# Values copied in another order on VectorE, then put on keys by SBUF-to-SBUF transfers, with row stores and Q chunks in another order

## The chip, the cores and the metric

The kernel runs on one core of a Trainium2 chip. Its engines take their instructions in order, each from its own queue, and wait for one another with semaphores: PE (TensorE, matmuls), DVE (VectorE), ACT (ScalarE), POOL (GpSimd) and SP (SyncE, which here only issues DMAs). ACT and POOL issue DMAs too. The metric is the device time of one execution in microseconds (us), the median of several runs; a change is called faster or slower when it moves the time by more than 2%.

## The reference

Two residual layers over x, which holds 128 sequences of 32 rows of 256 numbers. The first multiplies each sequence by a matrix that its condition selects; the second is attention with grouped heads, on a paged cache of keys and values.

```python
x = x + einsum('bct,bcd->bdt', x, weights[cond])          # 128 x 32 x 256
q, k, v = x @ Wq.T, x @ Wk.T, x @ Wv.T                    # 8 heads of q, 4 of k and v, 32 wide
q, k = rope(rms(q) * (1 + q_scale), pos), rope(rms(k) * (1 + k_scale), pos)
k_blocks[blk, :, off, :], v_blocks[blk, :, off, :] = k, v  # new rows into the pages
k_all, v_all = k_blocks[block_tables], v_blocks[block_tables]
scores = q @ k_all / 16, only where pos - 128 < kpos <= pos
x = x + (softmax(scores) @ v_all) @ Wo.T
```

pos runs over 32 rows from each sequence's kv_len. Two sequences may share a page, so every new row must be in its page before any page is read.

## The kernel before

A **tile** is 4 sequences, that is 128 rows (32 tiles, NT). A window of 128 keys and 32 new rows touches at most 11 pages of 16 keys (SLOTS); a page is a row of 2048 numbers, ordered head group, offset, channel. A **pair** of tiles (g) has its pages in one gather of 128 partitions, 16 slots for each of 8 sequences, of which 11 are used.

*The first 176 us.* PE and ACT form layer 0 and the projections of keys and values tile by tile (layer0, project_kv, keep_x1, keep_kv). DVE finds which pages are written and by whom, rotates the keys in five chunks (rope_keys) and POOL stores each tile's new rows to the DRAM tensor new_rows (put_rows, 32 indirect DMAs). When all rows are out, SP and ACT read them back page by page (read_back: three transfers of keys, three of values, 1 MB each), DVE merges them into the pages that get_base fetched (lay_back), and SP and ACT store the merged pages (upd). POOL then gathers pages: gather_cache takes a pair's pages from the cache, gather_new lays the merged pages over them and waits for the first to have landed. Meanwhile Q is projected, and DVE rotates it in 8 chunks of 4 tiles (rotate_q), each with a square and a root on ACT (square_q, root_q).

*The attention.* Each tile has two half stages j (two sequences each). PE in half stage j: attend(j-4), score(j), turn_v(j-1), turn_p(j-2), and project_o once a tile. Score adds the mask and the keys' product in PSUM; DVE takes the least of it (lowest_of, L727), ACT the exponentials (exps), PE turns them (turn_p) and ACT copies them out (keep_p).

*Values before.* A pair's values come as slots on partitions. DVE transposes 32 by 32 blocks (turn, into VT, two halves of 1024 columns for each pair, as for keys), PE transposes them once more into the PSUM bank V_PS (turn_v, L1067, four for each half stage), and ACT copies that out as VR (keep_v, L909), with keys on partitions, as attend (L1080) needs.

*What sets the order.* Everything is written out by hand: the queues are what the code emits. On POOL the attention is one loop over n, which makes tile n+2 ready:

```python
if n >= 2: gather_new(...)                     # of the pages asked for two n ago
wait kt_set (even n) or vt_set (odd n)
gather_cache(...)                              # keys at even n, values at odd n
scale_q(n + 2)                                 # L430
mask(n + 2)                                    # L440, 441, 443; waits for scored >= 2n + 2
```

The mask is needed by PE's score of tile n+2 (mask_set). In the rows below L415 is gather_cache, L425 gather_new, L377 w_diag, L384 get_base, L392 put_rows, L697 lay_back, L677 to L688 rotate_q, L719 turn, L1038 and L1046 score, L1058 turn_p, L593 a compare in the search for written pages. The whole of the code that the diff touches follows.

## Time and profile before

| | |
|---|---|
| Three runs | 434.51, 434.88, 442.21 us; median 434.88 |
| The profiled execution | 434.47 us, of which the profile's span is 432.6 us |
| Busy in the span | PE 342.9 us (79%), DVE 345.5 (80%), ACT 270.9 (63%), POOL 222.6 (51%) |
| Granted PE clock | mean 0.898 of full speed; half speed from about 112 to 205 us, but for some 7 us |
| Attention | from about 174 us to the end |

The profile is of one execution. The span runs from its first to its last instruction; the execution's own time is 1.9 us more. Busy time is the time in which an engine's instructions ran; on PE they are pipelined. The chain that ended last is followed back from the last instruction to what released each step, and lies to 56% on PE.

### The profile page before, as it was taken

How to read it: one execution, taken by the hardware profiler on the slowest of the kernel's cores; microseconds unless marked ns; L12 is line 12 of the kernel's file. 1: busy time of each engine (PE TensorE's matmuls, PEld its weight loads, DVE VectorE, ACT ScalarE, POOL GpSimd, SP SyncE). 2: the span in 40 equal slices, each digit the busy share in tenths (PEclk: the TensorE clock that was granted, in tenths of full speed). 3: DMA queues.
4: the chain of work that ended last, by engine and by line, in shares of the span. 5: the costliest groups of instructions: out<-in, count | busy, mean ns of one | idle time of the engine just before them, and what ended most of it. 6: DMA issues, size and time to landing. Idle time of an engine off the chain costs nothing.

```text
span 432.6 us, 13047 instructions
## 1 busy us (share of the span) xinstructions
PE 342.9 (79%) x5032; PEld 261.8 (61%) x5032; DVE 345.5 (80%) x637; ACT 270.9 (63%) x869; POOL 222.6 (51%) x247
## 2 busy tenths in 40 slices
PE   0399989996041003599999999999999999999996
PEld 0177878875030001377777777777777777777774
DVE  3999976899225992866798999989898998989842
ACT  1357677645010120575788888888888887888882
POOL 1323388777800104544575767667575766756200
PEclk9999999999758555555999999999999999999998
DMA  5999396122599546322234342333334343342101
GB/s 172 270 428 323 114 379 240 50 78 78 156 290 354 185 175 230 124 72 70 78 105 141 101 133 85 114 126 118 118 89 132 100 128 99 104 143 68 48 25 38
DMA packets 39894, 63.61 MB, mean 147 GB/s; under 512 B 12827, under 2 KB 34235, under 8 KB 35424
## 3 DMA queue, kind: packets, MB, share of 16 engines
q0 software_dynamic: 11760, 33.16, 23.7%
q1 hardware_dynamic: 21376, 17.59, 13.0%
q10 hardware_dynamic: 6736, 12.58, 8.9%
q8 instruction: 12, 0.20, 0.2%
q14 instruction: 10, 0.08, 0.1%
HBM read 93.08 MB, written 21.50 MB: 265 GB/s over the span
## 4 chain that ended last, share of the span: by engine, by line
PE 56%; DVE 16%; DMA 10%; POOL 9%; issue 7%; SPq 1%; ACT 1%; POOLq 0%; DVEq 0%
PE bank L1080 16%; PE bank L1046 12%; PE bank L1058 8%; PE bank L1067 8%; PE bank L1090 8%; POOL new_rows L392 7%; DMA arena<-new_rows 5%; PE bank L1038 4%; DVE arena L697 2%; DMA arena<-in_v_blocks,ints 2%; POOL arena L384 1%; DMA arena<-updated_v,ints 1%; DMA consts<-in_consts 1%; DVE arena L594 1%; DVE arena L593 1%
## 5 line engine op out<-in xcount | busy, mean ns | idle before, releaser
L719 DVE STREAM_TRANSPOSE arena<-arena 128x1024 f32<-128x1024 f32 x64 | 120.8, 1890 | 9.5 <-DMA arena<-updated_v,ints 9.5
L896 ACT ACTIVATE arena<-bank,arena 128x176 f32<-128x176 f32 x256 | 99.7, 405 | 17.6 <-DVE arena L727 17.6
L727 DVE TENSOR_REDUCE arena<-bank 128x2 f32<-128x352 f32 x128 | 59.9, 507 | 29.6 <-PE bank L1046 29.6
L1080 PEld LDWEIGHTS bank<-arena 88*64 88x64 f32 x2048 | 67.2, 142 | 14.3 <-issue 10.8
L1080 PE MATMUL bank<-arena 88*64 88x32 f32 x2048 | 74.4, 227 | 0.8 <-DVE arena L742 0.2
L903 ACT ACTIVATE arena<-bank 88x512 f32<-88x512 f32 x128 | 69.0, 589 | 3.1 <-PE bank L1058 3.1
L440 POOL TENSOR_SCALAR arena<-consts,small 128x176 f32<-128x176 f32 x32 | 28.2, 881 | 67.9 <-PE bank L1046 67.8
L909 ACT ACTIVATE arena<-bank 88x512 f32<-88x512 f32 x64 | 38.0, 594 | 39.6 <-PE bank L1067 39.3
L1046 PE MATMUL bank<-arena 32*64 32x176 f32 x1024 | 57.2, 341 | 0.0
L896 ACT ACTIVATION_READ_ACCUMULATOR arena<-bank,arena 128x1 f32 x256 | 52.9, 207 | 0.0
L1067 PE MATMUL bank<-consts,arena 128*88 128x128 f32 x256 | 43.5, 296 | 7.8 <-DVE arena L719 7.7
L1038 PE MATMUL bank<-arena 32*128 32x352 bf16 x128 | 21.7, 334 | 35.1 <-DVE arena L719 33.7
L1024 PE MATMUL bank<-wq_t,q_rows 128*128 128x256 f32 x128 | 31.0, 403 | 21.5 <-ACT q_rows L855 21.4
L1058 PE MATMUL bank<-consts,arena 64*88 64x64 f32 x1024 | 43.7, 228 | 0.0
L392 POOL DMA_INDIRECT new_rows<-arena,ints x32 | 37.8, 1182 | 9.6 <-issue 9.6
L1024 PEld LDWEIGHTS bank<-wq_t,q_rows 128*128 128x128 f32 x128 | 25.4, 202 | 26.8 <-ACT q_rows L855 23.0
L1058 PEld LDWEIGHTS bank<-consts,arena 64*88 64x88 f32 x1024 | 33.8, 125 | 12.7 <-issue 12.7
L1046 PEld LDWEIGHTS bank<-arena 32*64 32x64 f32 x1024 | 34.3, 140 | 11.9 <-issue 11.2
L1067 PEld LDWEIGHTS bank<-consts,arena 128*88 128x88 f32 x256 | 25.9, 128 | 25.4 <-issue 16.8
L1090 PE MATMUL bank<-wo_t,arena 128*128 128x256 f32 x128 | 36.8, 411 | 1.3 <-DVE arena L754 1.3
L954 PE MATMUL bank<-arena,q_rows 128*128 128x256 f32 x128 | 33.7, 388 | 0.0
L697 DVE COPY_PREDICATED arena<-bank,arena 128x2048 f32<-128x2048 int32 x6 | 14.2, 2409 | 20.3 <-DMA arena<-new_rows 20.3
(137 smaller groups left out, 530.2 us busy)
## 6 DMA issues: line engine op xcount, KB each, us to landing
x_res<-in_x SPq DMA_DIRECT2D x4, 1024.0 KB, 8.5
out<-arena SPq DMA_DIRECT2D x32, 128.0 KB, 1.7
arena<-new_rows SPq DMA_DIRECT2D x3, 1024.0 KB, 15.4
arena<-new_rows ACTq DMA_DIRECT2D x3, 1024.0 KB, 18.2
updated_k<-arena SPq DMA_DIRECT2D x3, 1024.0 KB, 9.8
updated_v<-arena ACTq DMA_DIRECT2D x3, 1024.0 KB, 6.1
consts<-in_consts SPq DMA_DIRECT2D x1, 885.5 KB, 5.0
l_rows<-q_rows SPq DMA_DIRECT2D x1, 512.0 KB, 3.0
```

What stands on the lines that cost most here:

```text
L392: pool.indirect_dma_start(new_rows, bass.IndirectOffsetOnAxis(row_idx[:, j:j + 1], 0), ROW[:, j, :], None, bounds_check=NW * BLOCK - 1, oo ...
L719: dve.transpose(turned[p][:, cols].rearrange("p (g k o) -> p g o k", g=G // 2, o=BLOCK), buf[p][:, cols].rearrange("p (g o d) -> p g o d", ...
L727: ins = dve.tensor_reduce(NMAX[m][:, 2 * r:2 * r + 2], S_PS[2 * c_ + r][:, 0:2 * KEYS].rearrange("p (y k) -> p y k", k=KEYS), AX.X, ALU.min)
L896: ins = act.activation(PR[c_][:, u, :], S_PS[2 * c_ + r][:, KEYS * y:KEYS * (y + 1)], ACT.Exp, bias=NMAX[m][:, u:u + 1], scale=-1.0, accum ...
L903: ins = act.activation(PT[m % 4][0:CH, 512 * x:512 * (x + 1)], P_PS[x][0:CH, :], ACT.Copy)
L1024: ins = pe.matmul(PS[2 + j % 4][:, 0:D], XT[j][:, P * half:P * (half + 1)], WQ_T[:, D * half:D * (half + 1)], start=(half == 0), stop=(hal ...
L1038: pe.matmul(S_PS[2 * c_ + r][:, 0:2 * KEYS].rearrange("p (y k) -> p y k", k=KEYS), REPEAT[rows, :], MASK[n2][rows, :].unsqueeze(1).to_broa ...
L1046: ins = pe.matmul(S_PS[2 * c_ + r][64 * x:64 * (x + 1), KEYS * y:KEYS * (y + 1)], QT[n2][rows, 64 * g:64 * (g + 1)], keys_of(KT[p], g, n2) ...
L1058: ins = pe.transpose(P_PS[x][0:CH, at_:at_ + 64], PR[m % 2][rows, u, CH * ch:CH * (ch + 1)], ident[rows, 64 * x:64 * (x + 1)])
L1067: ins = pe.transpose(V_PS[0:CH, P * (2 * x + ch):P * (2 * x + ch + 1)], keys_of(VT[p], 2 * y + x, n2)[:, CH * ch:CH * (ch + 1)], ident)
L1080: ins = pe.matmul(O_PS[c_][64 * x:64 * (x + 1), 64 * y + HD * r:64 * y + HD * (r + 1)], PT[m % 4][0:CH, at_:at_ + 64], VR[n2][0:CH, from_: ...
L1090: ins = pe.matmul(Y_PS, AT[b2][:, P * y:P * (y + 1)], WO_T[:, D * y:D * (y + 1)], start=(y == 0), stop=(y == 1))
```

## The change

*Values.* turn for values, turn_v and keep_v are gone. Instead DVE copies a pair's values into one of two buffers V_LAID, in the order offset, half page, group, channel (lay_v, two copies of 1024 columns for each pair, written by halves of the page's offsets), and SP issues 8 transfers for each pair that put each slot's row of 2048 numbers on 8 partitions of VR (spread, SBUF to SBUF, 88 partitions of 1 KB each). The keys' order changes to match: halves of a page's offsets come first, and the constant dist, KT and the reading of KT in score follow.

*Waits.* PE's wait for p_kept moves from after the score to before its last matmul; attend waits for v_spread. SP stores the output with spreads between.

*POOL's loop.* Both gather_new of a pair now stand at odd n, one behind the other, and the gather of values at the end of even n.

*Setup.* rope_keys(0) now precedes the search for pages (the loop over BACK) on DVE, its root comes at tile 12 instead of 18, and POOL's first seven row stores and two of three get_base stand among the w_diag. The values' read-back is asked for by ACT after the second read-back of keys and after root_q(4), not at once.

*Q chunks.* 6 chunks of 4 tiles ahead of the attention and 4 of 2 tiles inside its first four tiles, instead of 8 ahead.

The diff, cut to its core:

```diff
-        Q_FIRST = 5
+        Q_PARTS = tuple((j, j + 4) for j in range(0, 24, 4)) + tuple((j, j + 2) for j in range(24, NT, 2))
+        Q_FIRST, Q_AHEAD, QC = 4, 6, len(Q_PARTS)
+            def spread(g, p):
+                sp.wait_ge(v_laid, 2 * g + 2)
+                if not isinstance(g, int) or g >= 2:
+                    sp.wait_ge(summed_o, 4 * g - 4)
                 for b2 in range(2):
+                    for rg in range(TPS):
+                        first = T * rg + PADDED * b2
+                        to = 1024 * b2 + 2 * P * rg
+                        sp.dma_start(VR[p][0:CH, to:to + 2 * P], V_LAID[p][first:first + SLOTS, :]).then_inc(v_spread[p][b2], 16)
+            with sp.Fori(1, NG // 2) as i:
+                for p in range(2):
+                    spread(2 * i + p, p)
+                    store(4 * i + 2 * p - 3, 1)
+                    store(4 * i + 2 * p - 2, 0)
...
+                if n % 2 == 0 and g < NG:
+                    pool.wait_ge(kt_set, n + 2)
+                    gather_cache(g, *keys[:3])
+                if n % 2 == 1 and g < NG:
+                    gather_new(g, KG, k_in, upd[0])
+                    gather_new(g, VG, v_in, upd[1])
                 pool.wait_ge(qt_set, n + 1)
                 scale_q(n + 2)
                 mask(n + 2)
+                if n % 2 == 0 and g < NG:
+                    pool.wait_ge(v_laid, n + 2)
+                    gather_cache(g, *values[:3])
...
+            def lay_v(g, p, half):
+                dve.wait_ge(v_in[p], 16 * (g - p) + 32)
+                if not isinstance(g, int) or g >= 2:
+                    for b2 in range(2):
+                        dve.wait_ge(v_spread[p][b2], 32 * (g - p))
+                dve.tensor_copy(V_LAID[p].rearrange("p (o c g d) -> p c o g d", o=OFFS, c=2, d=HD)[:, half, :, :, :],
+                               VG[p].rearrange("p (g o d) -> p o g d", g=G, d=HD)[:, OFFS * half:OFFS * (half + 1), :, :]).then_inc(v_laid, 1)
...
-                    if more:
-                        turn(*turn_args, c_)
+                    if more and c_ == 0:
+                        turn(KG, KT, k_in, kt_set, g + 1, 1 - p, b2)
...
+                    if not loop and 1 <= n <= 2:
+                        lay_v(n - 1, n - 1, c_)
+                    elif b2 == 1 and (loop or n + 1 < NT):
+                        lay_v(g + 1, 1 - p, c_)
             for n in range(4):
                 stage(n, n, 0)
+                rotate_q(Q_AHEAD + n)
...
-                if n == Q_FIRST:
-                    act.wait_ge(rows_out, 16 * NT)
+                if n == Q_FIRST + 1:
+                    act.wait_ge(rows_back[0][ORDER[1]], 16)
                     for j in ORDER:
                         act.dma_start(*read_back(j, 1)).then_inc(rows_back[1][j], 16)
...
-                    exps(j, m)
-                    keep_v(j, m)
+                if not loop and j % 2 == 1 and j // 2 + Q_AHEAD < QC:
+                    n = j // 2 + Q_AHEAD
+                    root_q(n)
...
-                    pe.wait_ge(v_kept, j - 2 if m % 2 == 0 else j - 3)
+                    if m % 2 == 0:
+                        pe.wait_ge(v_spread[1 - m // 4][m // 2 % 2], 64 * (i + m // 4))
                     attend((m - 4) % 8)
```

**POOL, two tiles of its attention loop, before** (L425 gather_new, L415 gather_cache, L430 scale_q, L440 to L443 the mask; k_in0 and v_in0 count what has landed of a pair's keys and values):

```order
L425 DMA arena<-updated_k,ints 128x2048 [waits k_in0]
L415 DMA arena<-in_k_blocks,ints 128x2048 [waits kt_set]
L430 TENSOR_TENSOR arena<-q_rows,rstd_q 128x256 [waits q_rstd,qt_set]
L440 TENSOR_SCALAR arena<-consts,small 128x176 [waits scored,mask_set]
L441 TENSOR_SCALAR arena<-consts,small 128x176
L443 TENSOR_TENSOR arena<-arena 128x176 [waits lower_set]
L425 DMA arena<-updated_v,ints 128x2048 [waits v_in0]
L415 DMA arena<-in_v_blocks,ints 128x2048 [waits vt_set]
L430 TENSOR_TENSOR arena<-q_rows,rstd_q 128x256 [waits q_rstd,qt_set]
L440 TENSOR_SCALAR arena<-consts,small 128x176 [waits scored,mask_set]
L441 TENSOR_SCALAR arena<-consts,small 128x176
L443 TENSOR_TENSOR arena<-arena 128x176 [waits lower_set]
```

The same place after (L461 gather_new, L451 gather_cache, L466 scale_q, L476 to L479 the mask):

```order
L451 DMA arena<-in_k_blocks,ints 128x2048 [waits kt_set]
L466 TENSOR_TENSOR arena<-q_rows,rstd_q 128x256 [waits q_rstd,qt_set]
L476 TENSOR_SCALAR arena<-consts,small 128x176 [waits scored,mask_set]
L477 TENSOR_SCALAR arena<-consts,small 128x176
L479 TENSOR_TENSOR arena<-arena 128x176 [waits lower_set]
L451 DMA arena<-in_v_blocks,ints 128x2048 [waits v_laid]
L461 DMA arena<-updated_k,ints 128x2048 [waits k_in1]
L461 DMA arena<-updated_v,ints 128x2048 [waits v_in1]
L466 TENSOR_TENSOR arena<-q_rows,rstd_q 128x256 [waits q_rstd,qt_set]
L476 TENSOR_SCALAR arena<-consts,small 128x176 [waits scored,mask_set]
L477 TENSOR_SCALAR arena<-consts,small 128x176
L479 TENSOR_TENSOR arena<-arena 128x176 [waits lower_set]
```

Before, gather_new of the values comes in the iteration after their gather_cache has had a scale and a mask of time; after, it stands two instructions behind it and waits for its landing (v_in1), with that tile's scale and mask behind it.

**DVE, the start of the attention, before** (L667 turn_q, L719 turn, L727 lowest_of, L733 the inverse of the sums):

```order
L667 STREAM_TRANSPOSE arena<-arena 128x256 [waits q_scaled]
L719 STREAM_TRANSPOSE arena<-arena 128x2x16x32 [waits k_in0] x2
L719 STREAM_TRANSPOSE arena<-arena 128x2x16x32 [waits v_in0]
L727 TENSOR_REDUCE arena<-bank 128x2 [waits scored]
L727 TENSOR_REDUCE arena<-bank 128x2
L667 STREAM_TRANSPOSE arena<-arena 128x256 [waits q_scaled]
L719 STREAM_TRANSPOSE arena<-arena 128x2x16x32 [waits v_in0]
L727 TENSOR_REDUCE arena<-bank 128x2 [waits scored]
L727 TENSOR_REDUCE arena<-bank 128x2
L719 STREAM_TRANSPOSE arena<-arena 128x2x16x32 [waits k_in1]
```

The same place after (L701 turn_q, L754 turn, L771 lowest_of, L713 to L724 rotate_q):

```order
L701 STREAM_TRANSPOSE arena<-arena 128x256 [waits q_scaled]
L754 STREAM_TRANSPOSE arena<-arena 128x4x8x32 [waits k_in0] x2
L754 STREAM_TRANSPOSE arena<-arena 128x4x8x32 [waits k_in1]
L771 TENSOR_REDUCE arena<-bank 128x2 [waits scored]
L771 TENSOR_REDUCE arena<-bank 128x2
L701 STREAM_TRANSPOSE arena<-arena 128x256 [waits q_scaled]
L771 TENSOR_REDUCE arena<-bank 128x2 [waits scored]
L771 TENSOR_REDUCE arena<-bank 128x2
L713 TENSOR_REDUCE small<-wq_t 128x16 [waits q_squared]
L714 TENSOR_TENSOR arena<-q_rows,arena 128x512
L716 TENSOR_TENSOR arena<-q_rows,arena 128x16x16 x2
```

Ahead of the first lowest_of stood a turn that waits for the first pair's values; now stands one that waits for the second pair's keys, and a chunk of Q is rotated between the first two tiles.

**ACT, the stores of merged values and the first exponentials, before** (L855 keep_q, L860 root_q, L865 square_q, L885 the stores, L896 exps):

```order
L855 ACTIVATE q_rows<-bank 128x256 [waits q_done] x4
L860 ACTIVATE small<-small,consts 128x32 [waits q_summed]
L865 ACTIVATE arena<-q_rows 128x1024 [waits q_kept,q_rstd]
L860 ACTIVATE small<-small,consts 128x32 [waits q_summed]
L885 DMA updated_v<-arena 128x2048 [waits laid] x3
L896 ACT_TABLE_LOAD
L896 ACTIVATE arena<-bank,arena 128x176 [waits lowest]
L896 ACTIVATE arena<-bank,arena 128x176 x3
```

The same place after (L909 root_q, L917 square_q, L937 the stores, L948 exps):

```order
L909 ACTIVATE small<-small,consts 128x32 [waits q_summed]
L917 ACTIVATE wq_t<-q_rows 128x512 [waits q_summed,q_kept]
L937 DMA updated_v<-arena 128x2048 [waits laid] x3
L948 ACT_TABLE_LOAD
L948 ACTIVATE arena<-bank,arena 128x176 [waits lowest]
L948 ACTIVATE arena<-bank,arena 128x176 x3
L948 ACTIVATE arena<-bank,arena 128x176 [waits lowest]
L948 ACTIVATE arena<-bank,arena 128x176 x3
L909 ACT_TABLE_LOAD
L909 ACTIVATE small<-small,consts 128x16 [waits q_summed]
L917 ACTIVATE wq_t<-q_rows 128x512 [waits q_summed,q_kept]
```

The stores stand behind one root and square as before, but of an earlier chunk; a root, with two loads of function tables around it, has moved between the exponentials, and keep_v is gone.

## Rows read from the trace of the kernel before

**Rows 1.** Busy time by engine (count), granted clock, DMA share, GB/s, in the loop.

```profile
300.00:320.00 20.00, 20.00 (x380) 15.02 (x378) 18.34 (x34) 17.26 (x63) 12.78 (x16) 1.00 0.38 115
```

**Rows 2.** Timeline of PE in one stage of the loop: start us, us, engine.

```profile
304.30 0.83 PE L1046 MATMUL bank<-arena 32*64 32x176 f32 x16
305.06 0.64 PE L1067 MATMUL bank<-consts,arena 128*88 128x128 f32 x4
305.62 0.65 PE L1058 MATMUL bank<-consts,arena 64*88 64x64 f32 x16
306.20 1.01 PE L1080 MATMUL bank<-arena 88*64 88x32 f32 x28
```

**Rows 3.** Timeline of POOL over one tile; idle time before it in brackets.

```profile
224.88 1.09 POOL L425 DMA_INDIRECT arena<-updated_k,ints  x1 [0.15 <-issue]
226.28 0.99 POOL L415 DMA_INDIRECT arena<-in_k_blocks,ints  x1 [0.30 <-issue]
227.29 0.63 POOL L430 TENSOR_TENSOR arena<-q_rows,rstd_q 128x256 f32<-128x256 f32 x1
229.83 0.88 POOL L440 TENSOR_SCALAR arena<-consts,small 128x176 f32<-128x176 f32 x1 [1.91 <-PE bank L1046]
...
231.66 0.56 POOL L443 TENSOR_TENSOR arena<-arena 128x176 bf16<-128x176 f32 x1
232.38 1.09 POOL L425 DMA_INDIRECT arena<-updated_v,ints  x1 [0.16 <-issue]
```

**Rows 4.** Gathers of pages, line 415, 220 to 400 us: issue to landing.

```profile
DMA to landing us min/median/max: 4.6/5.4/6.4
```

**Rows 5.** Timeline of POOL ahead of its first row store.

```profile
42.02 1.26 POOL L377 TENSOR_TENSOR arena<-arena,consts 128x512 f32<-128x512 f32 x1 [4.96 <-PE bank L949]
48.76 1.26 POOL L377 TENSOR_TENSOR arena<-arena,consts 128x512 f32<-128x512 f32 x1 [5.48 <-PE bank L949]
51.30 1.14 POOL L384 DMA_INDIRECT arena<-in_k_blocks,ints  x1 [1.27 <-DVE lhs_tok L622]
```

**Rows 6.** Chain that ended last, in order of time: start us, us, what.

```profile
110.73 2.41 DMA new_rows<-arena,ints
...
116.21 20.01 DMA arena<-new_rows
...
143.77 6.96 DVE arena L697 x3
150.74 1.10 DVE small L677
...
155.82 1.09 DVE small L677
156.94 3.93 DMA updated_v<-arena
161.66 6.58 DMA arena<-in_v_blocks,ints
169.08 5.19 DMA arena<-updated_v,ints
...
186.38 1.85 PE bank L1080 x32
```

**Rows 7.** Timeline of DVE while POOL computes (second row) and not (first).

```profile
41.14 0.42 DVE L593 TENSOR_SCALAR arena<-rows,small 128x384 f32<-128x384 f32 x1
...
42.08 1.42 DVE L593 TENSOR_SCALAR arena<-rows,small 128x384 f32<-128x384 f32 x1
```

**Rows 8.** DVE by line and shape: busy us, mean ns, idle before.

```profile
L719 DVE STREAM_TRANSPOSE arena<-arena 128x1024 f32<-128x1024 f32 x64 | 120.8, 1890 | 9.5 <-DMA arena<-updated_v,ints 9.5
L727 DVE TENSOR_REDUCE arena<-bank 128x2 f32<-128x352 f32 x128 | 59.9, 507 | 29.6 <-PE bank L1046 29.6
```

**Rows 9.** Timeline of ACT as the attention begins.

```profile
158.81 1.28 ACT L896 ACT_TABLE_LOAD   x1 [1.56 <-issue]
```

**Rows 10.** DMA issues by line, KB each, median us to landing.

```profile
out<-arena SPq DMA_DIRECT2D x32, 128.0 KB, 1.7
```

More of the change, by code:

```diff
@@ L588, in _ @@
                 dve.tensor_tensor(*part, ALU.mult).then_inc(tables_q, 1)
-            for s in range(BACK):
-                same = SAME[s % 2]
-                link(dve.tensor_scalar(same, ROWS, blk[:, s:s + 1], None, ALU.is_equal))
-                dve.tensor_tensor_reduce(out=SAME_W[s % 2], in0=same, in1=c("writer"), scale=1.0, scalar=0.0,
-                                         op0=ALU.mult, op1=ALU.max, accum_out=match[:, s:s + 1]).then_inc(dve_step, 1)
-                steps[0] += 1
-            dve.wait_ge(dve_step, steps[0])
@@ L655, in _ @@
+            dve.tensor_tensor(LHS_TOK.rearrange("p (s t) -> p s t", t=T), row_of[:, 0:T].unsqueeze(1).to_broadcast([P, TPS, T]),
+                              c("seq_in_tile").unsqueeze(2).to_broadcast([P, TPS, T]), ALU.mult).then_inc(lhs_tok_set, 1)
             dve.wait_ge(row_ps, 1)
             dve.tensor_copy(row_idx, PS[6][:, 128:128 + NT]).then_inc(row_set, 1)
+            for s in range(BACK):
+                same = SAME[s % 2]
+                link(dve.tensor_scalar(same, ROWS, blk[:, s:s + 1], None, ALU.is_equal))
+                dve.tensor_tensor_reduce(out=SAME_W[s % 2], in0=same, in1=c("writer"), scale=1.0, scalar=0.0,
+                                         op0=ALU.mult, op1=ALU.max, accum_out=match[:, s:s + 1]).then_inc(dve_step, 1)
+                steps[0] += 1
@@ L919, in _ @@
             for j in range(8):
-                stage(j, j)
-            with act.Fori(1, NT // 4) as i:
+                stage(j, j, j // 4)
+            with act.Fori(1, NT // 4 - 1) as i:
                 for m in range(8):
-                    stage(8 * i + m, m)
-            stage(NS, 0)
+                    stage(8 * i + m, m, 2 * i + m // 4)
+            for j in range(NS - 8, NS + 1):
+                stage(j, j % 8, j // 4)
         @block.tensor
```

240 lines of the change are left out of this document (119 added, 121 removed).

## Prediction

> **What bounds the kernel now.** I read the windows of the loop first. Between 300 and 320 us PE is busy 20.00 of 20 us at full clock, DVE 18.34, ACT 17.26, POOL 12.78 [rows 1]: PE alone has no slack. The timeline of PE says what a half stage is made of: score, turn_v, turn_p, attend, with starts at 304.30, 305.06, 305.62 and 306.20 [rows 2], so turn_v holds a slot of 0.56 us. The timeline of POOL gives the period: from one gather_new (224.88) to the next (232.38) one tile takes 7.50 us, a pair 15.0, and in it POOL stands 1.91 us for PE's score before it may write the mask [rows 3]. So POOL waits for PE, not PE for POOL. Last I followed the chain that ended last through the setup: the last row store (110.73, 2.41 us), the read-backs (to 136.2), the merging of values (to 150.7), two rotations of Q, the stores of merged values (156.94), the gather of values (161.66), gather_new (169.08, 5.19 us, so to 174.27), and the first attend at 186.38 [rows 6]. Before 174 us the path is that chain, after it PE. I cost the two apart.
>
> **The loop: what PE and DVE lose.** PE loses four turn_v in each pair: 4 x 0.56 = 2.3 us, so its work falls from 15.0 to 12.7. ACT loses the copies out of PSUM and was not the bound. On DVE a pair held 18.34 / 20 x 15.0 = 13.75 us; two turns go (2 x 1.89 [rows 8]) and two lay_v come. No copy of 1024 columns within SBUF stands in the trace. The nearest row is a compare of 384 columns at 0.42 us [rows 7]: by its columns a lay_v takes 1.12, and as a single overhead not under 0.42. The same compare took 1.42 while POOL was computing, so each may also cost 1.0 more. I take 0.9, near the free row since few columns are needed to pay the fixed part. DVE: 13.75 - 3.78 + 1.8 = 11.8, at most 14.2.
>
> **The loop: POOL's new wait.** Here the change adds a wait. Before, gather_new of values stood a whole tile behind its gather_cache, so the pages had landed (idle 0.15 us [rows 3]). Now it stands two instructions behind it, and behind it on POOL are that tile's scale and mask, for which PE's score waits, and with that DVE's lowest_of and everything else. Nor can the gather start sooner: it stands behind the even tile's mask on the same queue. POOL's round for a pair, from one gather of values to the next, is then:
> - the landing L, counted from the issue, and the wake-up. In the chain the gather of values went out at 161.66, took 6.58 and the next instruction began at 169.08, so 0.84 after the landing [rows 6];
> - gather_new of values 1.1, scale 0.63, mask 2.39 (229.83 to 231.66, and 0.56) and 0.16 to the next issue [rows 3];
> - the next pair's gather of keys 1.01 (226.28 to 227.29), scale 0.63, mask 2.39, 0.16 [rows 3].
>
> Without L that is 9.31 us. For L the gathers of pages between 220 and 400 us give 4.6, 5.4 and 6.4 (least, median, most) [rows 4]. I take 5.2, a little under the median, since the gather of keys no longer overlaps a gather just ahead. The round: 14.5 us, ends 13.9 and 15.7. That is more than PE's 12.7 and DVE's 11.8, and so **POOL takes PE's place as bound**, and most of the 2.3 us comes back as PE's wait for the mask. POOL's instructions without the wait need about 11.2 us.
>
> The Trainium skill speaks of that landing: "DMA: Bandwidth & Descriptors", section on the anatomy of one DMA, gives a fixed cost near 2 us plus the bytes at 436 GB/s. For a gather of 1 MB an estimate by that page is 4.4 us, the round 13.7 and the total about 407 us. The least of the rows is 4.6 and their median 5.4, so the measurement decides against it.
>
> **The loop in sum.** Ten pairs run with gathers in them and full clock: 10 x (15.0 - 14.5) = -5 us, from -11 to +7. The last two pairs gather nothing and follow PE: -2.3. In the first four pairs PE saves 16 turn_v, about half of them at half clock (0.56 to 1.1 each), some 11.5 us; against this four half chunks of Q are rotated there by DVE, each half of 5.08 (reduces at 150.74 and 155.82 [rows 6]), and ACT changes its function table eight more times, 1.28 each [rows 9], between exponentials for which PE waits. I give back half: -5, from -11.5 to 0.
>
> **The setup: row stores.** POOL stood 5.48 us ahead of its last w_diag and 1.27 us for DVE ahead of its first get_base [rows 5]. The code now puts seven stores and two get_base between the w_diag, and rope_keys(0) and the row index ahead of the page search on DVE. At most all 6.75 us are filled, at least none. I take 4, since the index still has to be formed within that time.
>
> **The setup: read-backs.** Let R be the landing of the last row store, 113.15 before. Six read-backs together were asked for and had landed by 136.2, 23 us later [rows 6], 3 of them before the transfers began. Three alone take half of the 20: landed at about R + 12.9. lay_back takes 6.96 / 3 = 2.3 each [rows 6]. ACT asks for the values only behind the root of Q's fifth chunk, which needs one lay_back more and a reduce of 1.1 on DVE: about R + 16.8. Three values' read-backs take 12.5 to 14 more; then a lay_back, a reduce of 1.1 and a root lie ahead of the stores, at R + 33 to R + 35, against 156.94 - 113.15 = 43.8 before. It gains since keys are merged while values are still on their way. If the three values' transfers land together, their lay_backs stand in a row and 4.6 of the gain is lost. Gain 9.5 us, from 5 to 11. Stores, gather and gather_new (156.94 to 174.27) are untouched, but the first lowest_of now stands behind a turn of the second pair's keys, whose gather_new is the next in POOL's queue: 1.4 us (225 to 226.3 [rows 3]). First lowest_of: 174.3 - 4 - 9.5 + 1.4 = 162.2.
>
> **The filling.** From there to the first attend took 186.38 - 174.27 = 12.1 us. Now, in DVE's order, come the turn (1.9), lowest_of (two pairs of 0.5 [rows 8]), turn_q, half a rotation (2.5) with a wait of about 1.2 for a root behind a table load, another turn, then two lay_v, and then four transfers on SP, whose nearest rows land after 1.7 us [rows 10]. That makes about 17: 5 us lost. First attend at about 179.3, 7 earlier than before (from 0 to 12).
>
> **Sum.** 432.6 - 7 - 5 - 5 - 2.3 = 413.3 us of span. The execution takes 1.9 more, 434.47 against a median of 434.88: **415 us**.
>
> **Rivals.**
> - *POOL's wait does not bind.* If landing and wake-up together were under about 3.5 us, the round would fall to PE's 12.7, and ten pairs of some 12.9 give 399. For it: no other engine needs more. Against: of the gathers in rows 4 none landed under 4.6.
> - *DVE and POOL in each other's way.* A compare took 1.42 beside POOL's computing against 0.42 alone [rows 7], and lay_v comes just where POOL computes mask and scale. If each lay_v stops POOL for its whole time, the round is 1.8 longer, 16.3, and ten pairs give 18 back: 433, no change. It decides when the lay_v falls into POOL's masks, not into its wait. Against: DVE's lay_v waits for gather_new of values, behind which POOL has scale and mask at once, so one of the two is likely hit, but a turn did the same place's work before. The Trainium skill bears on this: "GPSIMD Engine Reference", section 1, says that POOL shares its SBUF interfaces with VectorE and contends with instructions in a 2-port mode, and "VectorE: DVE Perf Modes", the section on the tier table, counts an fp32 copy within SBUF among these. The rows of the compare agree with it; no row shows a copy.
> - *The landing gets longer, and the kernel slower than before.* The spread of a pair moves 0.7 MB (8 transfers of 88 partitions of 1 KB), about as much again as the gather's used rows, on the same 16 DMA engines, and it is asked for just when POOL has asked for the next gathers. Each us that L gains costs ten. From L = 7.2 on the kernel is slower than before; at 7.6 it takes 415 + 24 = 439. For it: in the setup the gather of values took 6.58 and gather_new 5.19 beside other transfers [rows 6]. Against: the DMA engines' share in the loop is 0.38 [rows 1].
> - *The setup does not do what it says.* If the values' read-backs are only asked for late and the stores come no earlier, the first attend stays where it was, or comes 2 us later: 422 to 424.
>
> **Chances.** POOL's wait as bound with the setup's gain (405 to 424): 0.60. POOL not the bound (399): 0.12. Shared port (433): 0.13. Longer landing (435 to 445): 0.06. No gain in setup (424): 0.09. The range of 399 to 434 takes in the bounds of L and of the setup and reaches to the second and third case. A difference of 2% (8.7 us) is about what a measurement of this kernel tells from none: faster means below 426.2, slower above 443.6. Faster is the first, the second and nearly all of the last case but some of the first case's upper end, 0.77; the shared port and most of the longer landing lie within 2%, 0.18; slower 0.05.
>
> **What would show it.** In the profile after, POOL waits in each odd tile some 4 us for the gather of values before gather_new; PE is no longer at 20 of 20 in the loop but stands some 1.8 us per pair, ended by POOL's mask, and the period of a pair is 14.5. lay_v takes 0.9. The values' stores come at about 143, the first attend at 179, and eight table loads lie among the first exponentials. I am wrong if the chain of waits in the loop runs along DVE or SP's spread instead, or if POOL finds the pages landed.

## The result, and the profile after

The changed kernel takes 471.37 us (median of 4 runs, 465.73 to 477.28) against 438.54 for the kernel before: 1.071 times as long (95% interval 1.060 to 1.082), where 415 us had been forecast. Executions of one kernel differ here by how long PE's clock stays at half (the kernel before took 434.04 us at a mean granted clock of 0.898 of full speed, 458.81 at 0.838), so ratios leave disturbed executions out, and where a kernel had too few others, its whole range is given. The profiled execution after took 474.35 us, with a span of 472.5 us.

The page of the kernel after, the span in 40 slices; PEclk is the granted clock in tenths of full speed:

```profile
PE   0399798983022323699998999999999999999996
...
PEclk9999999998557555555698877597567597596569
DMA  5999915225994632446466556546545556644311
```

In the loop PE is nearly as busy as before [rows 1], but at a clock that falls again and again: over windows of 1 us, half speed (1.2 GHz) held for some 119 of the 240 us behind the 232nd. Windows of 5 us of the kernel after (us, then busy time and count of PE, PEld, DVE, ACT, POOL, then clock, DMA share, GB/s):

```profile
245.00:250.00 5.00, 4.84 (x124) 3.79 (x124) 3.83 (x11) 4.23 (x19) 1.07 (x2) 1.00 0.73 196
250.00:255.00 5.00, 4.12 (x86) 3.05 (x80) 3.63 (x8) 3.30 (x9) 4.69 (x7) 1.00 0.63 159
255.00:260.00 5.00, 4.02 (x58) 3.07 (x60) 3.84 (x8) 3.42 (x16) 3.74 (x5) 0.56 0.72 162
...
295.00:300.00 5.00, 5.00 (x75) 3.90 (x76) 1.25 (x4) 0.96 (x5) 2.57 (x4) 0.50 0.55 154
300.00:305.00 5.00, 5.00 (x66) 3.81 (x63) 4.83 (x10) 2.96 (x12) 3.36 (x4) 0.50 0.59 150
```

Full clock, then a stop of PE at about 254, then half clock. From 290 to 307 PE is busy all the time, and slow. The timeline of the first such place in the kernel after, all engines (L461 gather_new, L754 the turn of keys, L771 lowest_of, L948 exps, L1126 attend):

```profile
249.41 1.02 POOL L461 DMA_INDIRECT arena<-updated_v,ints  x1 [3.93 <-DMA arena<-in_v_blocks,ints]
...
251.37 2.05 DVE L754 STREAM_TRANSPOSE arena<-arena 128x1024 f32<-128x1024 f32 x1 [1.80 <-DMA arena<-updated_k,ints]
...
251.55 1.28 ACT L948 ACT_TABLE_LOAD   x1
...
253.29 0.94 DVE L771 TENSOR_REDUCE arena<-bank 128x2 f32<-128x352 f32 x2
...
255.98 1.92 PE L1126 MATMUL bank<-arena 88*64 88x32 f32 x32 [1.86 <-ACT arena L948]
```

POOL waits 3.93 us for the values' landing, as forecast. But what stops PE is not the mask: DVE waits 1.80 for the merged keys, lowest_of and the exponentials behind it come late, and PE stands 1.86 us. The attend that follows takes 1.92 us in place of 1.12: the clock has fallen. In the same place ACT loads a function table, with none of the change's roots near; it does so again at 285.93, 319.59, 358.03 and 391.68, once in each turn of its loop (two pairs). Ahead of the last pair PE stood 0.44 us or more at full clock seven times in this profile (255.98, 272.48, 288.94, 322.91, 361.04, 394.70 and 428.59), and each time the clock was at half within 3 us.

The seven have different sources. Three (288.94, 361.04, 394.70) come 3.0 us behind a table load, with no wait of DVE for merged keys over 0.3 us. Ahead of 322.91 stand a load, 3.3 us before, and such a wait of 0.72 us; ahead of 428.59 a wait of 0.63 us and no load. Ahead of 272.48 there is neither. There lay_v (L763) took 1.33 us in place of 0.65, and beside it POOL's first instruction of the mask (L476) 1.50 in place of 0.89, and DVE's turn of keys began that much later. The timelines of DVE, POOL and PE:

```profile
266.65 1.33 DVE L763 COPY arena<-arena 128x1024 f32<-128x1024 f32 x1
...
267.22 1.50 POOL L476 TENSOR_SCALAR arena<-consts,small 128x176 f32<-128x176 f32 x1
...
267.90 2.03 DVE L754 STREAM_TRANSPOSE arena<-arena 128x1024 f32<-128x1024 f32 x1
...
272.48 1.77 PE L1126 MATMUL bank<-arena 88*64 88x32 f32 x32 [0.84 <-ACT arena L948]
```

The chain that ended last in the kernel after, its setup (start us, us, what), against [rows 6]:

```profile
108.27 2.99 DMA new_rows<-arena,ints
...
114.11 10.64 DMA arena<-new_rows
...
131.85 13.90 DMA arena<-new_rows
...
149.49 3.92 DMA updated_v<-arena
...
154.20 6.67 DMA arena<-in_v_blocks,ints
...
163.18 6.85 DMA arena<-updated_k,ints
...
186.10 7.08 DMA arena<-arena
...
193.31 1.92 PE bank L1126 x32
```

The stores of values come 7.5 us sooner (149.49 against 156.94), the first attend 7.0 us later (193.31 against 186.31). It waits for the spread, which lands 7.08 us after its issue. By starts of attend the kernel after has lost 7.0 us at the first pair and 11.3 at the third (234.5 against 223.2); at the end of the span it has lost 40.

### The profile page after: what moved, and what is told of

It is laid out like the page before. It is cut to its first block, busy times and chain, and to the rows that moved or that the text cites. A ratio compares the mean times of both kernels' runs of the same rounds, so it can differ in the third digit from the quotient of the medians.

```text
span 472.5 us, 12573 instructions
## 1 busy us (share of the span) xinstructions
PE 367.5 (78%) x4776; PEld 277.1 (59%) x4776; DVE 318.7 (67%) x649; ACT 252.6 (53%) x822; POOL 227.6 (48%) x247
## 4 chain that ended last, share of the span: by engine, by line
PE 45%; DMA 18%; POOL 9%; issue 9%; DVE 9%; ACT 6%; SPq 1%; ACTq 1%; POOLq 0%; DVEq 0%
PE bank L1126 14%; PE bank L1100 10%; PE bank L1136 8%; PE bank L1113 7%; DMA arena<-updated_k,ints 5%; DMA arena<-new_rows 5%; POOL new_rows L426 5%; PE bank L1090 3%; ACT arena L948 3%; DMA arena<-in_v_blocks,ints 2%; PE bank L1006 2%; DMA arena<-arena 1%; DVE arena L771 1%; PE bank L1001 1%; DMA arena<-in_k_blocks,ints 1%
## 5 line engine op out<-in xcount | busy, mean ns | idle before, releaser
L955 ACT ACTIVATE arena<-bank 88x512 f32<-88x512 f32 x128 | 68.9, 589 | 95.3 <-PE bank L1113 95.2
L948 ACT ACTIVATE arena<-bank,arena 128x176 f32<-128x176 f32 x256 | 100.0, 407 | 29.5 <-DVE arena L771 29.5
L771 DVE TENSOR_REDUCE arena<-bank 128x2 f32<-128x352 f32 x128 | 60.3, 512 | 81.1 <-PE bank L1100 80.7
L1126 PEld LDWEIGHTS bank<-arena 88*64 88x64 f32 x2048 | 84.0, 171 | 38.7 <-issue 29.3
L1126 PE MATMUL bank<-arena 88*64 88x32 f32 x2048 | 91.7, 252 | 18.8 <-DMA arena<-arena 12.2
L754 DVE STREAM_TRANSPOSE arena<-arena 128x1024 f32<-128x1024 f32 x32 | 64.7, 2027 | 22.1 <-DMA arena<-updated_k,ints 22.1
L1100 PE MATMUL bank<-arena 32*64 32x176 f32 x1024 | 73.7, 415 | 0.0
L948 ACT ACTIVATION_READ_ACCUMULATOR arena<-bank,arena 128x1 f32 x256 | 53.2, 208 | 0.0
L1136 PE MATMUL bank<-wo_t,arena 128*128 128x256 f32 x128 | 52.0, 546 | 1.3 <-DVE arena L798 1.3
L1100 PEld LDWEIGHTS bank<-arena 32*64 32x64 f32 x1024 | 41.9, 172 | 18.4 <-issue 14.8
L476 POOL TENSOR_SCALAR arena<-consts,small 128x176 f32<-128x176 f32 x32 | 30.4, 950 | 40.6 <-PE bank L1100 40.4
L1090 PE MATMUL bank<-arena 32*128 32x352 bf16 x128 | 25.5, 394 | 26.1 <-ACT arena L948 13.3
L461 POOL DMA_INDIRECT arena<-updated_v,ints x16 | 17.1, 1066 | 51.6 <-DMA arena<-in_v_blocks,ints 45.7
L1136 PEld LDWEIGHTS bank<-wo_t,arena 128*128 128x128 f32 x128 | 30.2, 261 | 8.8 <-DVE arena L786 1.4
L451 POOL DMA_INDIRECT arena<-in_v_blocks,ints x16 | 17.8, 1112 | 32.5 <-DMA updated_v<-arena 16.1
L477 POOL TENSOR_SCALAR arena<-consts,small 128x176 f32<-128x176 f32 x32 | 29.8, 930 | 0.0
```

What stands on the lines that cost most here:

```text
L754: dve.transpose(turned[p][:, cols].rearrange("p (g k o) -> p g o k", g=G, o=OFFS), buf[p][:, cols].rearrange("p (g o d) -> p g o d", g=G, ...
L771: ins = dve.tensor_reduce(NMAX[m][:, 2 * r:2 * r + 2], S_PS[2 * c_ + r][:, 0:2 * KEYS].rearrange("p (y k) -> p y k", k=KEYS), AX.X, ALU.min)
L948: ins = act.activation(PR[c_][:, u, :], S_PS[2 * c_ + r][:, KEYS * y:KEYS * (y + 1)], ACT.Exp, bias=NMAX[m][:, u:u + 1], scale=-1.0, accum ...
L955: ins = act.activation(PT[m % 4][0:CH, 512 * x:512 * (x + 1)], P_PS[x][0:CH, :], ACT.Copy)
L1090: pe.matmul(S_PS[2 * c_ + r][:, 0:2 * KEYS].rearrange("p (y k) -> p y k", k=KEYS), REPEAT[rows, :], MASK[n2][rows, :].unsqueeze(1).to_broa ...
L1100: ins = pe.matmul(S_PS[2 * c_ + r][64 * x:64 * (x + 1), KEYS * y:KEYS * (y + 1)] .rearrange("p (c k) -> p c k", c=2), QT[n2][rows, 64 * g: ...
```

## The experiments

The edits are cut to the lines that matter.

**First theory, W:** POOL's wait for the values' landing stops the mask and with it PE, and its clock falls. Rivals: the spread's transfers slow every gather (T); PE is slower by itself with the new layout (P).

*e1_newv_later.*

```diff
+                if n % 2 == 0 and 2 <= n and g - 1 < NG:
+                    gather_new(g - 1, VG, v_in, upd[1])
                 if n % 2 == 1 and g < NG:
                     gather_new(g, KG, k_in, upd[0])
-                    gather_new(g, VG, v_in, upd[1])
```

> The changed kernel, but POOL issues gather_new of values one tile later, ahead of the next even tile's gather of keys, as far behind its gather_cache as before the change. Theory W (POOL's wait for the landing of the values' pages stops the mask, PE idles, and its clock falls to half for long stretches): the waits of 3 to 4 us ahead of gather_new of values go, a pair takes 12.7 to 13.5 us at full clock from the end of the warm-up (about 235 us) to the end, total 405 to 420 us. Rival T (the spread's transfers slow the gathers and everything that moves data): the landings stay at 6 us, the waits move to another place, total above 450. Rival P (PE itself is slower with the new layout or waits for the spread): PE stays the bound at half clock, total 455 to 475.

465.46 us (455.84 to 476.62), 1.065 times before (1.042 to 1.089). POOL no longer waits for the values, but PE still stands seven times at full clock, up to 3.36 us, and the clock falls each time. W falls: that wait alone is not the cause. From 205 us on DVE waits for merged keys 7.5 us in this profile, and POOL 15.8 us for the keys' gathers. The time lies in the ranges of T and of P, which e3 and e5 test.

*e2_before_pool.* The kernel before with POOL's loop as after:

```diff
+                if n % 2 == 0 and g < NG:
+                    pool.wait_ge(vt_set, n + 2)
+                    gather_cache(g, *values[:3])
```

> The kernel before, with nothing changed but POOL's loop, which gets the order of the changed kernel (gather of values behind the even tile's mask, both gather_new at odd tiles). No spread, turn_v still there. Theory W: POOL's round of about 15.5 to 16.5 us goes over PE's 15.0, PE idles a little in each pair and its clock falls at times: 445 to 470 us. Rivals T and P: without the spread the order costs little, the landings stay at 5.4 us: 433 to 440.

439.79 us, 1.003 times before (0.996 to 1.010). Where PE has turn_v, POOL's order costs nothing: 15.1 us in a pair and no stop.

*e3_half_spread.*

```diff
-  sp.dma_start(VR[p][0:CH, to:to + 2 * P], V_LAID[p][first:first + SLOTS, :])
+  sp.dma_start(VR[p][0:CH:2, to:to + 2 * P], V_LAID[p][first:first + SLOTS, 0:BW // 2])
```

> The changed kernel, but each of the spread's transfers moves half of its bytes (44 of the 88 partitions; the other half of the values is left out, so the output is not the reference's). Theory W: the gathers of values land at most 0.3 us sooner, POOL still waits 3 us for them, total 462 to 472. Rival T: landings of the gathers back at 5.4 us or less and the total at 440 to 455.

463.12 us (455.83 to 466.20). The gathers of pages land after 5.6 us (median, 220 to 400 us) against 6.0 in the kernel after and 5.4 before [rows 4], so the spread does lengthen them; but with half of it gone the kernel is some 8 us faster, not 30. T explains little.

*e4_lay0_early.*

```diff
+            for half in range(2):
+                lay_v(0, 0, half)
             for n in range(4):
                 stage(n, n, 0)
```

> The changed kernel, but lay_v of the first pair stands ahead of the first tile's stage on DVE and not behind the second's, so that the first spread can start some 14 us sooner. If the spread is what the first attend waits for, the first attend comes at 183 to 187 us in place of 193, and the total is 6 to 10 us less, 458 to 465, with the loop as slow as in the changed kernel. Rival (the filling waits for DVE's rotations and ACT's table loads as much as for the spread): first attend at 190 or later, total within 3 us of the changed kernel.

458.09 us (449.77 to 459.22), 13 less than the changed kernel. PE's timeline in this kernel shows the first attend at 182.02 and no longer behind a transfer:

```profile
182.02 1.93 PE L1130 MATMUL bank<-arena 88*64 88x32 f32 x32 [1.42 <-ACT arena L952]
```

So the place of the first lay_v on DVE cost 11 us of the filling; the loop stayed slow.

**Second theories.** K: DVE's turn of keys, now one half in each tile and so a tile earlier, waits for the landing of merged keys. S: PE without turn_v is short of work, and any small delay stops it.

*e5_landings_off.* e4 and POOL's loop in an order without waits for landings (the lines taken out are not shown):

```diff
                 scale_q(n + 2)
+                if n % 2 == 0 and g < NG:
+                    pool.wait_ge(v_laid, n + 2)
+                    gather_cache(g, *values[:3])
+                    gather_new(g, KG, k_in, upd[0])
+                if n % 2 == 1 and g + 1 < NG:
+                    pool.wait_ge(kt_set, n + 3)
+                    gather_cache(g + 1, *keys[:3])
                 mask(n + 2)
+                if n % 2 == 1 and g < NG:
+                    gather_new(g, VG, v_in, upd[1])
```

> The changed kernel with lay_v of the first pair early, and POOL's loop in an order in which nothing should wait for a landing: the gather of keys is asked for ahead of the odd tile's mask (some 5 us sooner), gather_new of keys and the gather of values stand ahead of the even tile's mask, gather_new of values behind the odd tile's. Theory K (DVE's turn of keys, a tile earlier than before the change, waits for the landing of gather_new of keys, with lowest_of behind it; PE then stands 2 to 3 us and its clock falls to half for some 15 to 25 us each time): DVE's waits for the merged keys go, the clock stays at full from the end of the warm-up on, a pair takes 12.7 to 13.5 us, total 395 to 415. Rival S (PE, with turn_v gone, is short of work between its score and the exponentials, and stalls and loses its clock whatever POOL does): PE still stands 1 to 2 us for ACT's exponentials at several places, half clock for a third of the loop, total 435 to 455.

455.68 us, but from 424.20 to 456.01. DVE waited for merged keys only 0.7 us in the whole loop, and the stops of 2 to 3 us are gone. In the loop five of 0.44 to 0.78 us stay, and the clock falls behind each. So K alone does not do. P falls here: at full clock and without a stop a pair takes 12.7 us (427.73 to 440.42), as forecast for PE. The timelines of ACT and of PE in this kernel at one of them, and two windows:

```profile
308.84 1.28 ACT L953 ACT_TABLE_LOAD   x1
```

```profile
311.86 1.13 PE L1131 MATMUL bank<-arena 88*64 88x32 f32 x32 [0.45 <-ACT arena L953]
312.92 0.32 PE L1095 MATMUL bank<-arena 32*128 32x352 bf16 x2
313.17 1.43 PE L1105 MATMUL bank<-arena 32*64 32x176 f32 x16
```

```profile
305.00:310.00 5.00, 5.00 (x104) 3.89 (x104) 4.96 (x11) 4.71 (x13) 4.56 (x6) 1.00 0.34 91
...
315.00:320.00 5.00, 5.00 (x54) 3.65 (x54) 1.84 (x6) 2.62 (x10) 1.25 (x1) 0.50 0.61 192
```

The score behind the stop takes 1.43 in place of 0.82 us. All five stops come 3.0 to 3.4 us behind a table load (236.66, 275.17, 308.84, 347.06, 380.68).

*e6_filler.* The changed kernel and, in each half stage of PE:

```diff
+                    for x in range(4):
+                        pe.transpose(V_PS[:, P * x:P * (x + 1)], ident, ident)
```

> The changed kernel with four transposes of a constant into a free PSUM bank in each half stage, in the place and of the size of the four turn_v that the change removed; nobody reads them. Rival S: with as much work on PE as before, the stalls are filled, the clock stays full after the warm-up, 438 to 450, faster than the changed kernel though PE does more. Theory K: the waits for landings come to more than PE's added 2.3 us in a pair, PE still stands 1 us and more, the clock still falls: 455 to 480.

446.35 us, 1.022 times before (1.012 to 1.033): by the ratios 21 us faster than the changed kernel, 25 by the medians, though PE does 2.3 us more in each pair. From 232 us on all waits for landings are still there (POOL 49 us, DVE 11), but only one stop of PE over 0.3 us is left (0.48 us at 287.23), and the clock holds behind it; it had fallen once, for 7 us, behind a stop of 1.92 us at 222.92:

```profile
PEclk9999989999655655555969999999999999999998
```

*e7_before_half_turn and e11_before_quarter_turn.* turn_v with `range(1)` for x, and in e11 for ch too.

> The kernel before with two of the four turn_v in each half stage left out (half of the values never reach VR, so the output is not the reference's). PE's work falls to 13.85 us in a pair, just above DVE's 13.75. Theory K: nothing else changes, no landing is waited for, PE stays busy or nearly so and at full clock: 412 to 425. Rival S: PE now stands a little in each half stage and its clock falls in stretches: 433 to 460.

> The kernel before with three of the four turn_v of each half stage left out (three quarters of the values never reach VR, so the output is not the reference's). PE has 13.3 us in a pair, less than DVE's 13.75, and nothing waits for a landing. Theory S: PE now waits for DVE or ACT in each pair, and where one stop reaches 0.4 us the clock falls: slower than with two left out, 425 to 455, though PE does less. Rival K: DVE sets the pace at full clock, 13.75 us in a pair, 408 to 420.

e7: 427.83 us, 0.985 (0.974 to 0.995). e11: 418.54, 0.951 (0.930 to 0.973), some 13.8 us in a pair. e7 lies between the two forecasts, e11 in that of K. Neither profile has a stop over 0.3 us in the loop or a fall of its clock there. So S in its plain form falls too: less work on PE does no harm by itself, as long as nothing else in the kernel stops it.

*e8_keys_late.*

```diff
-                    if more and c_ == 0:
-                        turn(KG, KT, k_in, kt_set, g + 1, 1 - p, b2)
+                    if more and b2 == 1:
+                        turn(KG, KT, k_in, kt_set, g + 1, 1 - p, c_)
```

> The changed kernel, but DVE turns both halves of a pair's keys in the odd tile, as before the change, in place of one in each tile. Theory K: DVE's waits for the merged keys are gone, only POOL's wait for the values' landing is left (14.5 us in a pair): 420 to 445. Rival D (DVE has two turns and two lay_v in the odd tile, some 8.5 us of work against PE's 6.35, so that lowest_of comes late there): PE stands for the exponentials in each odd tile and the clock falls, 455 to 485.

451.14 us, 1.039 (1.028 to 1.050). DVE no longer waits for merged keys, and the stops of 2 us are gone. In the loop five of 0.45 to 0.87 us are left, each 3.0 us behind a table load, each followed by half clock; one of 1.28 us at 205.98, which waits for a spread, comes before them. POOL still waits 41 us for landings from 232 us on, so those waits alone make no stop of 2 us. The time lies between the forecasts of K and D.

*e9_off_filler2 and e10_off_filler1.* e5 with two transposes of a constant in each half stage, and with one.

> The kernel of e5_landings_off (no wait for a landing, early lay_v of the first pair) with two transposes of a constant in each half stage, half of the turn_v that the change removed, so that PE has 13.8 us in a pair. Theory S (PE with too little work comes to a stop of 0.4 us and more at the exponentials of tiles in which DVE turns keys, and each such stop is followed by 13 to 29 us at half clock): the stops that were left in e5 (0.44 to 0.8 us) are filled, the clock stays full after the warm-up, 412 to 420, faster than both kernels. Rival K (the waits for landings are the loss, and e5 was slow for another reason): as e5 or slower, 424 to 460.

> The same with one transpose of a constant in each half stage (PE 13.25 us in a pair). Theory S: stops of 0.44 us become some 0.2 us, those of 0.8 stay over 0.4: full clock most of the time, 405 to 435, and more spread between executions than with two. Rival K: as e5, 424 to 460.

e9: 422.46 us, 0.964 (0.954 to 0.974). e10: 422.07, 0.965 (0.947 to 0.984). Neither has a stop over 0.25 us in the loop; a pair takes 14.4 and 14.0 us, and the clock is full from about 222 us to the last pair. e9 comes out a little above the forecast of S, e10 within it. Windows of e9:

```profile
300.00:320.00 20.00, 19.92 (x398) 14.99 (x398) 16.00 (x39) 16.11 (x56) 15.40 (x19) 1.00 0.64 170
```

**Third theory, L:** the stops that are left come from the load of the exponentials' table. The instruction order of the changed kernel has it at the head of ACT's loop, since the last root of Q stands just ahead of the loop; in the order before, no load is in the loop. The Trainium skill ("ScalarE: Activation LUTs", the section on what a load costs) has some 1.28 us for the load itself, as the rows here, and some 1.4 more for a drain, which the rows in the loop do not show: in e5 the load starts at 308.84, as keep_p ends, and the first exponential behind it at 310.14.

*e12_off_no_load and e13_after_no_load.* e5, and the changed kernel, each with one exponential of a single column behind the last root:

```diff
                     if n + 1 < QC:
                         square_q(n + 1)
+                    else:
+                        act.activation(EXP_AT, c("ident")[:, 0:1], ACT.Exp)
```

> The kernel of e5_landings_off with one exponential of a single column behind the last root of ACT, ahead of its loop, so that the load of the exponentials' function table, which stood at the head of the loop and ran once in each turn of it (two pairs), stands ahead of the loop. Theory L (that load, 1.28 us ahead of the exponentials, is what made PE stand 0.44 to 0.8 us three us later in e5, once in two pairs, and each such stop is followed by half clock): no stop of PE over 0.3 us in the loop, full clock after the warm-up, 12.7 to 13.4 us in a pair, 400 to 417. Rival K2 (DVE's turn of keys or the landings make these stops): stops of 0.4 us and more stay, 424 to 456 as e5.

> The changed kernel with that one exponential ahead of ACT's loop and nothing else. Theory L with landings beside it: the stops that came 3 us behind a load go; those with a late landing of the merged keys alone stay at some places (0.84 us at 272 in the changed kernel's profile): 425 to 450, half clock for less than half as long in the loop as in the changed kernel. Rival K2 (the load is beside the point, the landings make the stops): 455 to 475. If the load were all of it: 412 to 425.

e12: 419.49 us, 403.35 to 433.36, against 455.68 for e5. The median is a little above the forecast of L. The stops behind loads are gone; in its profile one of 1.05 us is left that waits for a spread, and one of 0.41, followed by 17 and 3 us at half clock. e13: 460.45 us (457.24 to 473.16), 1.053 (1.050 to 1.057): five stops are left, 1.64 to 3.07 us, each behind a wait of DVE for merged keys of 1.60 to 2.76 us. That is the range of rival K2, and from 232 us to the last pair half clock takes 82 us against 119 in the kernel after, not less than half: L forecast too much. The timelines of DVE and of PE in e13 at the first:

```profile
249.25 2.04 DVE L755 STREAM_TRANSPOSE arena<-arena 128x1024 f32<-128x1024 f32 x1 [2.01 <-DMA arena<-updated_k,ints]
```

```profile
253.84 1.92 PE L1129 MATMUL bank<-arena 88*64 88x32 f32 x32 [2.06 <-ACT arena L949]
```

Neither cause alone is the loss. With the loads gone, the late merged keys stop PE (e13, 11 us less than the kernel after); with those gone, the loads do (e5, 2 us less than e4; e8); with both gone (e12), or the keys in time and the loads covered by filler (e9, e10), the loop is fast. e5, e9, e10 and e12 hold the early lay_v of e4 too, which is worth 13 us by itself; no run takes the load out of e4 alone.

*e14_before_load and e15_quarter_turn_load.* The kernel before, and e11, with a root of one column ahead of ACT's loop:

```diff
+            act.activation(EXP_AT, c("ident")[:, 0:1], ACT.Sqrt)
             with act.Fori(1, NT // 4) as i:
```

> The kernel before with one root of a single column ahead of ACT's loop, so that the load of the exponentials' table stands at the head of the loop and runs in each turn. Theory L: PE has 15.0 us in a pair and is two half stages of work ahead of the exponentials' end, so the load is covered: 434 to 442, no half clock in the loop. Rival (a load in the loop stops PE whatever its work): 450 to 480.

> The kernel of e11_before_quarter_turn (before, with three of four turn_v left out, 418 at full clock) with the same load in ACT's loop; nothing of the change's transfers, waits or orders is in it. Theory L: without the cover of turn_v the load stops PE some 0.4 to 1 us in each turn of the loop and half clock follows: 428 to 455, above e11 by 10 and more. Rival (the load costs its 1.28 us at most): 416 to 426.

e14: 454.79 us (442.96 to 463.27), slower than forecast and in the range of the rival; but in its profile half clock lasts from the start of the attention to 258 us, and behind that come six loads, no stop over 0.3 us and no fall before the last pair. Why full clock came so late in these runs was not found. e15: 425.17 us, 0.976 (0.973 to 0.980), 7 above e11: its first load stops PE for 0.79 us at 217.95, and the clock is at half from 221 to 235; the later ones stop it about 0.2 us, without a fall. By its time this too is the range of the rival. So the load without the change's orders stopped PE long enough only once; that it matters more in the changed kernel because lowest_of comes late there too is not shown by a run of its own.

**What was left.** *e16_off_no_load_filler1* is e12 with one transpose in each half stage. *e17_warm_start* adds 56 transposes behind PE's second score, and *e18_before_warm_start* puts 36 into the kernel before, behind the first.

> The kernel of e12_off_no_load (no wait for a landing, no load in ACT's loop, early lay_v of the first pair) with one transpose of a constant in each half stage (PE 13.25 us in a pair). If short stops of PE are all that is left, the transposes take them out: every execution keeps full clock once it has it, 13.3 to 13.6 us in a pair, 408 to 417 with less spread than e12 (403 to 433), faster than both kernels. If the clock falls for another reason, the spread stays and the median is as e12's, 418 to 425.

> The same with 56 transposes of a constant behind PE's second score, into the 13.8 us for which PE stood there. If half clock in the first pairs (20.5 us a pair against 13.4) comes from PE's standing in the filling, full clock comes before the first attend and two or three pairs are 5 to 7 us shorter: 393 to 405. If stops in the filling (DVE's rotations, the landings) bring half clock back all the same: 408 to 418.

> The kernel before with 36 transposes of a constant behind PE's first score, into the 8 us for which PE stood ahead of the first turn_v. By the same reason the first two pairs (22 and 15 us) get shorter, 422 to 431 with less spread than before; by the other, 433 to 440.

e16: 421.96 us, 0.959 (0.949 to 0.968): the spread narrows (414.10 to 425.05), the median does not get better than e12's. e17: 419.30, **0.952 (0.949 to 0.955), the lowest ratio of the kernels that still form the reference's output**; 13.8 us in a pair (the fastest single execution, 403.35 us, was of e12). Its clock was full from 164 to 171, half from there to 198, and full from 198 on but for 3 us. e18: 447.93 (433.22 to 463.16), no gain: half clock returned at 177. Both medians lie above either forecast. So work in the filling gave little, and the half clock at the attention's start stays open.

## Why the prediction was wrong

- **The failed step** is the sum of the loop: "Ten pairs run with gathers in them and full clock". It took for granted that a stop of PE costs its own length. At half clock a pair takes 20.6 us (193.31 to 213.93), at full clock without stops 12.7 to 13.3 (e5 and e13). 119 us at half clock are then, as an estimate, a loss of 119 x (1 - 13.0 / 20.6) = 44 us. From the forecast span to the measured one (413.3 to 472.5) it is 59 us, of which the setup has 14, so the estimate is about the rest. That it fits so closely is in part luck: the forecast had 14.5 us for a pair and not 13.0, and the stops themselves (5.5 us) and the first two pairs (41.2 us against 36.9) make up for most of that. None of the rivals had the clock, though the table of the kernel before named half clock up to 205 us.
- **POOL's new wait** was there with the size forecast: 14.8 us from one gather of values to the next (243.10 to 257.89) against 14.5. But PE never stood for the mask, and at 240.54 POOL itself still waited 1.20 us for PE's score. What came late were the merged keys: gather_new of keys now goes out behind the even tile's mask, 1.4 us behind the gather of values (244.49), and landed 6.85 us later at 251.35, where gather_new took 4.7 to 5.5 us before (220 to 400 us). DVE had stood ready for its turn since 249.57, and that it now turns a half of the keys a tile earlier was not costed at all. The waits in the loop ran along DVE, which the prediction had named as a sign of being wrong. With filler in the place of turn_v (e6) a pair takes 15.0 to 15.6 us from 233 us on, nearly as before, and little of it matters.
- **The table loads:** eight more among the first exponentials were foreseen. The one at the head of the loop was not, and it stands in the instruction order.
- **The setup:** 14 us too good. The last row store landed 1.9 us sooner (forecast 4); ACT began to ask for the values at 128.41, R + 17.2 (forecast 16.8), but its three issues took 9.32 us; the read-back landed after 13.9 us, within the 12.5 to 14 taken, and gather_new of keys after 6.85, where 5.2 had been taken. The filling, from the turn that waited for those keys (170.06) to the first attend, took 23 us, not 17: the spread landed after 7.08 us, not 1.7, the nearest row having been a transfer of another kind. e4 shows that 11 us of this hung on where lay_v stands.
- **Right:** PE's share (12.7 us in a pair, seen in e5 from 427.73 to 440.42), and lay_v cheap (0.71 us in the mean, forecast 0.9). The longer landing came in part (gathers of pages 6.0 us in the median against 5.4).
- **The rival of DVE and POOL in each other's way** came in small: from 232 us on, nine of POOL's mask instructions took 0.3 to 0.6 us longer than the others, each beside a lay_v, 4.3 us together and not 1.8 in each pair; in the kernel before none did. One of the seven stops (272.48) stands behind such a place; no run takes this cause out by itself.
- **Slips in the sum:** the last two pairs save 2.3 us each (12.7 against 15.0 in e5), and not 2.3 together. The terms listed for the filling come to some 13 us, not 17. In the first rival 3.5 us is about the limit for the landing alone (12.7 - 9.31 = 3.4); with the wake-up it is 4.2.

## What to carry to other kernels

Work taken off the engine that bounds a loop is also cover taken off every short wait of the others; list those waits (a landing that an instruction now meets earlier, a load at a loop's head) before counting the gain. On PE a stop costs what it lasts and the half clock behind it, so a loop that stops 0.45 to 0.87 us every two pairs (e8, first attend at 185.8 us) was slower here than the kernel before (first attend at 186.3), which has 2.3 us more work in each pair. Where a function of another table is used just ahead of a loop, look in the instruction order for a load inside it; one dummy call ahead of the loop moves it out.

## What the runs showed of the hardware

- Of 46 stops of PE of 0.41 to 3.4 us at full clock, over eleven profiles, from 195 us to the last pair, 44 were followed by half clock (the two others are 0.45 us at 357.06 in e3 and 0.48 us at 287.23 in e6); of 12 stops of 0.24 to 0.32 us, one was. Half clock then lasted 3 to 31 us, though PE did not stand again in it. Both lengths are of this loop with its many small matmuls.
- The half clock at the start of the attention lasted to 203 us in one profile and to 258 in another (e7, e14), with PE busy from about 180 on in both.
- A reordering copy of 128 x 1024 f32 in SBUF took 0.65 us on DVE, 0.71 in the mean, and up to 1.33 beside POOL's computing. An SBUF-to-SBUF transfer of 88 KB took SP 0.84 us to issue; the one in the chain landed 7.08 us after its issue. The output stores of 128 KB on SP's queue landed after 2.8 us in the median, 1.7 in the kernel before, and 1.9 in e5 with the same spread.
